# Gram folds by chunk, mixing matrices transposed on VectorE and placed by ScalarE, and key norm transposes one quarter earlier in a fused three-layer kernel

## The edit

Three things.

- Cross-attention: the key norms of a sequence are transposed in the third quarter (r == 2) rather than the fourth. The spreading matmul of the next sequence's first quarter comes right behind the scores of the last quarter, and VectorE's copy of it one quarter earlier, as for all other quarters.
- Folds by chunk: the fold of a head pair is four matmuls of 256 columns, one for each chunk of 32 partitions, rather than two of 512. The rows of `a_bh` are ordered by chunk and then by head; stores of Grams stay four for each of four loads, each load is four DMAs of 8 partitions rather than one of 32, and the last two of the 16 are issued by GpSimd's queue. Beta comes in four DMAs.
- Mixing: in place of the way through DRAM (3 stores, 12 DMAs into `bd`), VectorE transposes `m_bh` in blocks of 32x32 into `mixing`, and ScalarE copies it for each head pair into a rotating `bd` twice, times a 0/1 column (`chunk`). The output matmul of pair k waits for its own two copies. The memset of the old `bd` is gone. `FINAL` now ends its second part at row 4 rather than 8, so that the second part comes later, and `WARM` is 18 rather than 26.

```diff
...
@@ -232,7 +232,7 @@
                     uses += [("qp", 1, r)]
                 if a >= 1 and r:
                     uses += [("probs", a - 1, r - 1)]
-                if r == 3 and 1 <= n <= B:
+                if r == 2 and 1 <= n <= B:
                     uses += [("norms", n - 1)]
                 if a == GB + 2:
                     uses += [("out", 0, r)]
@@ -456,7 +456,7 @@
                     wait(pe, s_max, s)
                     pe.matmul(scores[:, 0:S], qp[b // GB][:, b % GB, 4 * hg:4 * hg + 4, :].rearrange("c h t -> c (h t)"),
                               ctxT[:, b, :], start=True, stop=True).then_inc(s_s, 1)
-                    if hg < Q4 - 1:
+                    if s + 1 < STEPS:
                         spread_norms(s + 1)
                 for use in uses:
                     if use[0] == "out":
@@ -465,8 +465,6 @@
                         transposed(use)
                 if product:
                     projected(product)
-                if s is not None and s % Q4 == Q4 - 1 and s + 1 < STEPS:
-                    spread_norms(s + 1)
...
@@ -612,7 +610,7 @@
 
             for q, (s, uses, product) in enumerate(plan):
                 if s is not None:
-                    if s % Q4 == 0:
+                    if s == 0:
                         norms_out(s)
                     dve.wait_ge(s_kc, s + 1)
                     dve.wait_ge(s_s, s + 1)
@@ -626,7 +624,7 @@
                     dve.tensor_scalar(mneg[:, s % 16:s % 16 + 1], mx[:, s % 16:s % 16 + 1], -1.0, None, ALU.mult).then_inc(s_neg, 1)
                     if s:
                         reciprocal(s - 1)
-                    if s % Q4 < Q4 - 1:
+                    if s + 1 < STEPS:
                         norms_out(s + 1)
                     if s:
                         normed(s - 1)
...
+        pool.tensor_tensor(self.chunk[:, :], self.amask[:, 0:HALF:2], self.amask[:, 1:HALF:2], ALU.add).then_inc(s_masks, 1)
...
-    ROWS = P // LOADS
...
     g_dram = nc.dram_tensor("gram", (P, T, 2 * T), F32, kind="Internal").ap()
-    m_dram = nc.dram_tensor("mixing", (P, T, T), F32, kind="Internal").ap()
...
-    WARM = 26
+    WARM = 18
...
-    g_sb = m.sb("g", [P, 2, TB])
+    g_sb = m.sb("g", [P, 2, 8, 2 * T])
     a_bh = m.sb("a_bh", [P, T, 2, T])
 
     m_bh = E[:, 0, :, :, :].rearrange("p q f c -> p (q f c)").rearrange("p (s t) -> p s t", t=T)
-    bd = m.sb("bd", [P, H * NT, P])
+    mixing = m.sb("mixing", [P, 4 * K8, T])
+    bd = m.sb("bd", [P, 16, 2, T])
...
-    s_ar = m.sem("ar")
+    s_ar, s_ar_pool = m.sem("ar"), m.sem("ar_pool")
...
-    FINAL = ((T // 2, T), (T // 4, T // 2), (0, T // 4))
+    FINAL = ((T // 2, T), (4, T // 2), (0, 4))
...
-        wait(pool, s_gsum, 2 * (k - 1) if k > 1 else 0)
+        wait(pool, s_gsum, k - 1 if k > 1 else 0)
...
-        dve.wait_ge(s_ar, 16 * LOADS)
+        dve.wait_ge(s_ar, 16 * (LOADS * GB - 2))
+        dve.wait_ge(s_ar_pool, 16 * 2)
...
+        dve.wait_ge(s_mix, len(FINAL))
+        dve.transpose(mixing[:, :, :].rearrange("p n t -> p t n"),
+                      m_bh.rearrange("p s t -> p t s")).then_inc(s_mixing, 1)
...
-    def place_mixing(eng, i, groups):
-
-        first, end = FINAL[i]
-        for b4 in groups:
-            eng.dma_start(bd[T * b4 + first:T * b4 + end, :, T * b4:T * b4 + T],
-                          m_dram[b4:P:GB, first:end, :].rearrange("n s t -> s n t")).then_inc(s_bd, 16)
+    def store_grams(eng, e):
+
+        for b4 in range(GB):
+            first = T * b4 + 8 * e
+            eng.dma_start(g_dram[first:first + 8, :, :].rearrange("n s c -> s n c"),
+                          g_sb[T * b4:T * b4 + T, e % 2, :, :]).then_inc(s_gw[e], 16)
+
+    def load_grams(eng, e, chunks, done):
+
+        eng.wait_ge(s_gw[e], 16 * GB)
+        for b4 in chunks:
+            first = T * b4 + 8 * e
+            eng.dma_start(a_bh[first:first + 8, :, :, :].rearrange("n s a t -> n (s a t)"),
+                          g_dram[first:first + 8, :, :].rearrange("n s c -> n (s c)")).then_inc(done, 16)
...
             sp.wait_ge(s_made, BT)
-            sp.dma_start(beta[:, :], bt[:, :]).then_inc(s_beta, 16)
+            for b4 in range(GB):
+                sp.dma_start(beta[T * b4:T * b4 + T, :],
+                             bt[:, :].rearrange("h (i j t) -> h i j t", i=2, j=GB)[:, :, b4, :]).then_inc(s_beta, 16)
...
-            def load_grams(e):
-                sp.wait_ge(s_gw[e], 16 * 4)
-                sp.dma_start(a_bh[ROWS * e:ROWS * e + ROWS, :, :, :].rearrange("p s a t -> p (s a t)"),
-                             g_dram[ROWS * e:ROWS * e + ROWS, :, :].rearrange("r s c -> r (s c)")).then_inc(s_ar, 16)
-
             for e in range(LOADS):
                 sp.wait_ge(s_gev, e + 1)
-                for j in range(4):
-                    r = ROWS * e + B * j
-                    sp.dma_start(g_dram[r:r + B, :, :].rearrange("b s c -> s b c"),
-                                 g_sb[32 * j:32 * j + 32, e % 2, :].rearrange("s (b c) -> s b c", c=2 * T)).then_inc(s_gw[e], 16)
-                load_grams(e)
-            sp.wait_ge(s_cleared, 1)
-            for i, (first, end) in enumerate(FINAL):
-                sp.wait_ge(s_mix, i + 1)
-                sp.dma_start(m_dram[:, first:end, :].rearrange("r s t -> r (s t)"),
-                             m_bh[:, first:end, :].rearrange("r s t -> r (s t)")).then_inc(s_mw[i], 16)
-                sp.wait_ge(s_mw[i], 16)
-                place_mixing(sp, i, range(GB if i < len(FINAL) - 1 else 2))
+                store_grams(sp, e)
+                load_grams(sp, e, range(GB if e < LOADS - 1 else 2), s_ar)
...
-            pool.memset(bd[:, :, :], 0.0).then_inc(s_cleared, 1)
...
+            load_grams(pool, LOADS - 1, range(2, GB), s_ar_pool)
...
-                for o8 in range(2):
-                    pe.wait_ge(s_half, 4 * k + 2 * o8 + 2)
-                    if k % 2 == 0 and o8 == 0:
-                        wait(pe, s_gev, k // 2)
-                    j = 2 * (k % 2) + o8
-                    pe.matmul(banks[32 * j:32 * j + 32, GSUM, :], fold,
-                              pairs[:, k % 2, 2 * o8:2 * o8 + 2, :].rearrange("p q c -> p (q c)"),
-                              start=True, stop=True).then_inc(s_gsum, 1)
+                pe.wait_ge(s_half, 4 * k + 4)
+                if k % 2 == 0:
+                    wait(pe, s_gev, k // 2)
+                for b4 in range(GB):
+                    mm = pe.matmul(banks[T * b4:T * b4 + T, GSUM, N * (k % 2):N * (k % 2) + N], fold,
+                                   pairs[:, k % 2, :, 2 * T * b4:2 * T * b4 + 2 * T], start=True, stop=True)
+                mm.then_inc(s_gsum, 1)
...
                         for _ in range(WARM):
                             pe.matmul(banks[:, OUT, :], identb[:, :],
                                       diag[:, 0:BB // 2, :].rearrange("p b t -> p (b t)").bitcast(BF16), start=True, stop=True)
-                        pe.wait_ge(s_bd, 16 * GB * len(FINAL))
+                    pe.wait_ge(s_bd, k + 1)
...
                             for r in range(2):
                                 half = slice(64 * r, 64 * r + 64)
                                 mm = pe.matmul(banks[64 * h:64 * h + 64, OUT + r, 64 * t:64 * t + 64],
-                                               v_sb[half, k, t, 64 * h:64 * h + 64], bd[half, 4 * k + t, half],
+                                               v_sb[half, k, t, 64 * h:64 * h + 64], bd[half, 4 * (k % 4) + t, :, :].rearrange("p g t -> p (g t)"),
                                                start=True, stop=True)
                     mm.then_inc(s_o, 1)
...
+            def place_mixing(k):
+
+                if k == 0:
+                    act.wait_ge(s_mixing, 1)
+                wait(act, s_o, k - 3)
+                for g in range(2):
+                    ins = act.activation(bd[:, 4 * (k % 4):4 * (k % 4) + 4, g, :], mixing[:, 4 * k:4 * k + 4, :], ACT.Copy,
+                                         scale=chunk[:, g:g + 1])
+                ins.then_inc(s_bd, 1)
...
-                    act.wait_ge(s_gsum, 2 * k + 2)
+                    act.wait_ge(s_gsum, k + 1)
                     if e > 1:
-                        act.wait_ge(s_gw[e - 2], 16 * 4)
-                    act.copy(g_sb[:, e % 2, :], banks[:, GSUM, :]).then_inc(s_gev, 1)
+                        act.wait_ge(s_gw[e - 2], 16 * GB)
+                    act.copy(g_sb[:, e % 2, :, :].rearrange("p n c -> p (n c)"), banks[:, GSUM, :]).then_inc(s_gev, 1)
...
                 if s == OUT_STEP:
-                    act.wait_ge(s_mw[-1], 16)
-                    place_mixing(act, len(FINAL) - 1, range(2, GB))
+                    place_mixing(0)
                 for k in past(LAG_O):
                     act.wait_ge(s_o, k + 1)
                     wait(act, s_y, 4 * (k - 3) if k > 3 else 0)
                     act.copy(zT[:, k % 4, :].rearrange("p (t r c) -> p r t c", r=2, c=64),
```

(22 more changed lines are left out.)

## The program it belongs to

```python
def cross(x, ctx):                       # Wq, Wk, Wv, Wo, gq, gk
    q = rmsnorm(x @ Wq) * gq; k = rmsnorm(ctx @ Wk) * gk; v = ctx @ Wv
    return softmax(q k^T / sqrt(128)) v @ Wo

def delta(x):
    q = l2norm(silu(conv(x @ Wq))) * 128**-0.5
    k = l2norm(silu(conv(x @ Wk))); v = silu(conv(x @ Wv))
    g = -exp(A_log) * softplus(x @ Wf1 @ Wf2 + dt_bias)   # 8 groups a head
    beta = sigmoid(x @ Wb)
    for t in range(32):
        S = S * exp(g[t])
        S = S + k[t] * (beta[t] * (v[t] - k[t] S))
        o[t] = q[t] S
    y = rmsnorm(o * silu(x @ Wg + bg)) * norm_w
    return y @ Wo

x = x + cross(layernorm(x), ctx)
x = x + delta(layernorm(x))
x = x + ffn(layernorm(x))                # 8-bit activations, ternary weights, F = 704
```

## Baseline

| what | value |
|---|---|
| time, median of 3 runs | 374.54 us (374.39 to 376.44) |
| time of the profiled execution | 374.82 us |
| span of its slowest core | 373.1 us (cores 368.4 to 373.1) |
| TensorE matmul busy | 316.9 us, 85% |
| VectorE busy | 242.9 us, 65% |
| ScalarE busy | 197.8 us, 53% |
| GpSimd busy | 148.5 us, 40% |
| moved by DMA | 27.20 MB in 21582 packets, 10152 of them under 512 B |

### Its profile

The page is one execution under the profiler, slowest core; times in us unless marked ns, Lnnn a source line. Parts: engine busy times, 40 slices in busy tenths (PEclk is TensorE's granted clock), DMA queues, the critical chain, the costliest instruction groups (busy, mean ns, idle before and its releaser), DMA issues. The chain is left out here.

```text
span 373.1 us, 7823 instructions; the slowest of 8 cores (368.4 to 373.1 us)
## 1 busy us (share of the span) xinstructions
PE 316.9 (85%) x2993; PEld 207.3 (56%) x2994; DVE 242.9 (65%) x594; ACT 197.8 (53%) x409; POOL 148.5 (40%) x252
## 2 busy tenths in 40 slices
PE   0999899989999997999897979998897766499545
PEld 0434674546464453747676757776586652378322
DVE  0555218696565876660479859999789696046875
ACT  1356656767795982453059746874373440233052
POOL 6533970245811121240217546679614000357301
PEclk9999999999999998999998789999998999569966
DMA  7999820440000005300006970120220012000000
GB/s 154 309 286 275 197 96 1 123 119 0 2 0 1 3 0 135 90 1 2 0 6 169 272 278 21 42 45 19 58 59 0 0 47 55 16 3 4 0 3 28
DMA packets 21582, 27.20 MB, mean 73 GB/s; under 512 B 10152, under 2 KB 18600, under 8 KB 19880
## 3 DMA queue, kind: packets, MB, share of 16 engines
q1 hardware_dynamic: 21016, 26.63, 26.3%
q10 hardware_dynamic: 528, 0.07, 0.1%
HBM read 24.64 MB, written 2.03 MB: 72 GB/s over the span
## 5 line engine op out<-in xcount | busy, mean ns | idle before, releaser
L433 PE MATMUL xa_wide<-xa_wk,xa_ctxT 128*128 128x512 f32 x128 | 63.3, 623 | 9.8 <-DMA xa_wk<-in_L_xattn_Wk 9.5
L523 ACT ACTIVATE xa_sq<-xa_wide 128x1024 f32<-128x1024 f32 (+1 forms) x38 | 38.7, 1022 | 25.2 <-PE xa_wide L433 24.0
L591 DVE TENSOR_REDUCE xa_ssk<-xa_sq 128x8 f32<-128x1024 f32 x32 | 38.8, 1213 | 5.3 <-ACT xa_sq L523 5.3
L433 PEld LDWEIGHTS xa_wide<-xa_wk,xa_ctxT 128*128 128x128 f32 x128 | 23.1, 198 | 30.4 <-issue 29.0
L1212 PE MATMUL da_banks<-da_xnT,da_wvg 128*128 128x256 f32 x128 | 31.6, 396 | 7.0 <-ACT dw_wq L1475 5.1
L1212 PEld LDWEIGHTS da_banks<-da_xnT,da_wvg 128*128 128x128 f32 x128 | 24.2, 197 | 12.0 <-ACT dw_wq L1475 5.8
L1172 POOL TENSOR_TENSOR da_pairs<-da_pairs,dw_wq 128x512 f32<-128x512 f32 x8 | 10.2, 1272 | 46.1 <-ACT da_pairs L1483 46.1
L623 DVE CUSTOM_DVE_ANT_0 xa_ssb<-xa_scores,xa_rkb 128x257 f32<-128x257 f32 x32 | 13.6, 424 | 22.2 <-issue 15.6
L1523 DVE SCALAR_TENSOR_TENSOR da_kq<-da_banks,dw_taps,da_kq 128x240 f32<-128x240 f32 (+2 forms) x68 | 26.2, 451 | 0.0
L1545 DVE TENSOR_TENSOR da_prod<-da_banks,da_E 128x512 f32<-128x512 f32 x32 | 20.7, 681 | 7.5 <-PE da_banks L1237 7.1
L1016 POOL TENSOR_TENSOR da_pairs<-da_prod 128x256 f32<-128x256 f32 x32 | 22.8, 730 | 6.3 <-DVE da_prod L1545 6.0
(11 more groups left out here) (276 smaller groups left out, 702.4 us busy)
## 6 DMA issues: line engine op xcount, KB each, us to landing
dw_wk<-in_L_xattn_Wq SPq DMA_DIRECT2D x1, 2048.0 KB, 15.6
xa_wo<-in_L_xattn_Wo SPq DMA_DIRECT2D x1, 2048.0 KB, 25.8
dw_wq<-in_L_attn_Wq SPq DMA_DIRECT2D x1, 2048.0 KB, 13.4
dw_wk<-in_L_attn_Wk SPq DMA_DIRECT2D x1, 2048.0 KB, 10.1
da_wo<-in_L_attn_Wo SPq DMA_DIRECT2D x1, 2048.0 KB, 12.9
da_wvg<-in_L_attn_Wv SPq DMA_DIRECT2D x1, 2048.0 KB, 19.3
da_wvg<-in_L_attn_Wg SPq DMA_DIRECT2D x1, 2048.0 KB, 21.5
dw_wk<-in_L_ffn_w_T SPq DMA_DIRECT2D x2, 704.0 KB, 6.9
```

What stands on the lines that cost most here:

```text
L433: mm = pe.matmul(out, ctxT[:, use[1], i * P:(i + 1) * P], wk[:, cols], start=True, stop=True)
L523: act.activation(sq[0:rows, n % 2, :], values, ACT.Square).then_inc(s_sq, 1)
L591: dve.tensor_reduce(dst[:, 8 * half:8 * half + 8], sq[0:rows, n % 2, :].rearrange("p (h d) -> p h d", d=DH), AX.X, ALU.add).then_inc(s_red, 1)
```

## Timing with the edit

Run time went down by 0.69%.

The changed kernel takes 373.13 us (median of 19 runs), the kernel before 375.62 us in as many; the ratio is 0.9931, 95% interval 0.9903 to 0.9958. That is a gain of 2.5 us between the medians, where 7.2 us were forecast. Two of the 19 executions of the kernel before, at 399.2 and 401.8 us, had cores at a lower clock, and the ratio leaves such executions out. The profiled execution took 374.25 us. Its slowest core spans 372.5 us, and its cores lie between 362.9 and 372.5 us, where before they lay between 368.4 and 373.1.

A forecast was written before the change was run, and what follows sets the result against it. TensorE was taken to bound cross-attention, and the wait for the mixing matrices every engine behind the solve. Terms 3.3 + 2.5 + 2.6 - 0.4 = 8.0 us, reduced to 7.2 for other waits, gave 367.3 us, range 363.8 to 371.3.

The forecast's parts named there:

- folds and mixing, forecast to gain 4.7 us: Behind cross-attention: outputs starting 2.5 us sooner and 2.6 us from full clock in them, less 0.4 us for Gram loads.
- Cross-attention gains 3.3 us by not waiting for VectorE's copy: Spreading matmul at each sequence's start: issued a quarter ahead, it no longer waits 3.8 us in all; 3.3 us taken.
- The outputs start 2.5 us sooner: Behind the solve: a transpose (1.2 to 1.7 us) and two copies (0.6 us) replace a 5.00 us DMA wait; start near 317.6.
- This risk: Ahead of the outputs: TensorE idles about 4 us, so the clock may fall before 18 warming matmuls, 4.0 us, up to 8.
- The output phase runs at full clock and gains 2.6 us: First to fifth head pair: 14.2 us at half clock becomes 11.6 us at full clock, as warming ends closer to the outputs.
- The Gram loads cost the solve 0.4 us: Start of the solve: Gram loads through two queues may cost up to 1 us, of which 0.4 us was counted.
- Nothing on the clock inside the Gram stage: Gram stage: folds were said to keep their columns; the sum has no term for the clock there.
- the ways to the other side: Key norms late, 0.5 us in each of 8 sequences; loads hold solve 2 us; half-clock warming until 320: 376.5 us; slower 0.03.

## Review

### Why the prediction was wrong

The direction was right: faster, 0.9931. The size was not: 7.2 us were forecast, 367.3 us with a range up to 371.3, and 373.13 us measured, 2.5 us less than the kernel before. **The main cause of the measured gain is the key norm part alone:** cross-attention, from the first key projection to delta attention, took 170.2 us in place of 175.5 on the mean of 8 cores, and with only this part changed 169.6 to 170.7 us. **The main cause of the missing gain is that folds and mixing, forecast to gain 4.7 us, cost time:** in the profiles the stages behind cross-attention became 3.2 us longer in sum, and with the key norms put back as before, cores at full clock took 372.0 us against 369.3 us of the kernel before. (On cores whose clock was held at 0.81 behind cross-attention the same two parts gained 0.9 us.) The largest share of that is the output phase, 2.0 us longer where 2.6 us less were forecast.

- *Cross-attention gains 3.3 us by not waiting for VectorE's copy.* The mechanism held, and the term was too small: 5.4 us. The wait of 3.8 us went as forecast. It was mostly one wait of 2.51 us, behind which the clock fell to 1.2 GHz on every core; without the wait that fall is gone too. A wait was priced, and the clock behind it was not. These 2.1 us more than forecast were not foreseen and hide part of the miss: without them about 0.4 us of the 2.5 us would be left, by an estimate, so that the direction came out clear of noise is partly luck.
- *The outputs start 2.5 us sooner.* They start 1.2 us sooner (4.5 us behind the start of the last part of the mixing matrices, before 5.8). The transpose was estimated at 1.2 to 1.7 us from a multiply of a quarter of its size, and took 2.06 us. The two copies took 0.69 us, forecast 0.6. Then TensorE was not ready: its warming matmuls, begun after 4.07 us of idle time, ran mostly at half clock, 6.8 us for 18, and ended 1.6 us behind the copies. This risk was named and part of it was counted. With the old parts of the mixing matrices and 26 warming matmuls put back, the start came at 3.2 and 3.3 us on the cores at full clock, which is last part, transpose and copies alone.
- *The output phase runs at full clock and gains 2.6 us.* This is the step that failed most: it lost 2.0 us, 4.6 us away. The forecast took 14.2 us from the first to the fifth head pair, half clock, and put four pairs at the 2.91 us of a later pair in its place, 11.6 us. But a later pair is limited by TensorE and the first ones are not; after the change this stretch took 15.5 us on core 0 (and before, the last 2 of its 14.2 us were at full clock already). The warming did bring the clock to full at the first output matmul. But the first 6 us of this phase are a chain through ScalarE and GpSimd in which TensorE is busy about two fifths of the time, and behind them the clock fell to half for 10 us, now just over the stretch in which TensorE sets the pace: the eight output projections took 3.78 us in it against 1.99 at full clock. Before, a fall of 10 to 14 us began between 2.8 us ahead of the first output matmul and 0.4 us behind it, and so covered the sparse start, where it costs little. Moving it back with the old parts and warming gave 22.6 us for the phase in place of 24.8, with ScalarE's new copies in place; filling the gaps with unused matmuls kept the clock from falling on all 16 traced cores, at 0.81. The Trainium skill, "TensorE: Matmul & The Clock Gate", section "What's actually happening", says that the clock is throttled by default and that activity releases it; the trace agrees in direction, with 0.50 from 323.3 us on, behind 5 us in which TensorE was busy for 2.1, and 1.00 again from 333.5 us on, behind stretches in which it was busy throughout. A forecast of "full clock from here on" needed the busy share of what follows, and the timeline before had it.
- *The Gram loads cost the solve 0.4 us.* VectorE waits 1.74 to 2.35 us for the last of them where it did not wait. The loads in four pieces of 8 partitions need 4.7 to 5.6 us from the first issue, one of 32 needed at most 4.0. GpSimd's queue was suspected, wrongly: with all loads on SyncE's queue the wait was 2.7 to 3.3 us on cores at full clock. The Trainium skill, "DMA: Bandwidth & Descriptors", section "Issuing engines are not separate DMA queues", says that DMAs of any issuing engine run on the same 16 DMA engines; that a second queue gained nothing (5.6 to 6.5 us from first issue to solve with one queue, 5.7 to 6.2 us with two, on the same kind of chip) agrees with it. Whether the pieces or their small number of partitions cost more was not tried.
- *Nothing on the clock inside the Gram stage.* It grew by 1.8 us, the wait for the loads included, and unevenly. The folds by chunk bring falls of the clock: behind the early one that every core has, 37 of 56 cores with these folds, over all traces, have one or two more ahead of the solve, and 3 of 24 with the old folds. The earlier start of delta attention isn't needed for them, as with the old key norms and the new folds 5 of 8 cores had them. With the new folds and full clock, six cores without a further fall took 89.4 to 91.4 us, the kernel before 90.1 to 91.0 without one; so the wait alone doesn't make this stage longer. Ten cores with further falls took 91.7 to 95.0 us. Late in the stage TensorE pauses for 0.9 to 2.0 us on 55 of the 56 cores with the new folds and on none of the 24 with the old ones, on core 0 until a product that stands in VectorE's queue behind six instructions of the convolution. That the pause makes the late fall, and the falls these cores slow, is read from this order, not tried.

The further 0.7 us of the solve stage was not traced to a cause.

In the profiled pair a mean gain of 3.2 us became 0.6 us, as the slowest core after the change was 4.9 us above the mean, the slowest before 2.4. Of the 4.9 us, 2.1 are from the Gram stage and 1.8 from chance: this core's first key weights came at 10.0 us, those of the mean at 8.2. Over all 19 executions of the changed kernel the slowest core is 3.2 us above the mean (1.5 to 5.3). One pair of profiles isn't enough to read this spread.

Of the ways to the other side that the forecast named, one did not come: the key norms were ready in time (0.7 us of waiting for GpSimd's part of them in all). Two did: the loads did hold the solve 2 us, and the warming did run at half clock.

### What to carry to other kernels

Where TensorE alternates between sparse and full stretches, price the clock by what the engine does just before each full stretch, and not by how well it was warmed ahead of a sparse one: matmuls without use belong into the gaps next to the full stretch, or nowhere. When a wait of a few microseconds goes, look behind it for a fall of the clock that goes too. With several cores and the slowest as the metric, read every stage on all of them, and over several executions: when a stage differs between cores, count what the slow ones have and the others do not, here the falls of the clock. And compare cores at the same clock: the same two parts cost 2.7 us at full clock and gained 0.9 us where it was held.

### What the runs showed of the hardware

- VectorE's transpose of 32x32 blocks took 2.06 us for 1024 f32 a partition, read and written with a stride, 2.0 ns an element. A multiply of 512 elements took 0.69 us on the same engine.
- A copy that reached TensorE 2.51 us late cost 4.1 us on core 0: the wait, and 1.55 us more for the eight matmuls behind it, which met a clock of 1.2 GHz. All 8 cores had that fall.
- On the chips of the experiments the granted clock stood at 0.81 on most cores from about 186 us to the end, but for falls to half, and on some from 15 to 30 us on; it is neither of the usual levels. The Trainium skill, "TensorE: Matmul & The Clock Gate", section "Seeing it yourself", tells of a limit of 13/16 of the clock for a whole die once three of its cores run dense matmuls. The figure agrees. The scope does not: in the profile of the changed kernel all 8 cores kept full clock through 170 us of cross-attention, and with the gaps filled two cores of a die stood at 0.81 from 18 us on while the other two had full clock until 186 us. What sets it off is not shown. At 0.81 a head pair of the output phase took 3.41 us, at full clock 2.91.
